# Softmax aggregation over a graph: pairs of edge groups on 84-node spans, with the one-hot as the stationary operand

### Which function is being tuned?

```python
def _softmax_aggregate(msg, dst, n):
    m = jax.ops.segment_max(msg, dst, num_segments=n)
    ex = jnp.exp(msg - m[dst])
    denom = jax.ops.segment_sum(ex, dst, num_segments=n)
    alpha = ex / denom[dst]
    return jax.ops.segment_sum(msg * alpha, dst, num_segments=n)

def _genconv(x, src, dst, W1, b1, g, be, W2, b2):
    n = x.shape[0]
    msg = jax.nn.relu(x[src]) + EPS_MSG
    out = _softmax_aggregate(msg, dst, n) + x
    h = out @ W1 + b1
    mu = h.mean(axis=0)
    var = h.var(axis=0)
    h = (h - mu) * jax.lax.rsqrt(var + EPS_BN) * g + be
    h = jax.nn.relu(h)
    return h @ W2 + b2
...
for i in range(3):
    x = _genconv(x, src, dst, W1[i], b1[i], gamma[i], beta[i], W2[i], b2[i])
    x = jax.nn.relu(x)
...
e = jax.nn.relu(ea @ ew.T)
...
agg = jax.ops.segment_sum(e, dst, num_segments=x.shape[0])
...
e2 = jax.nn.relu(e2 @ few.T + feb)
```

### What does the change do?

Two groups make a pair, whose targets lie in a span of 84 nodes; the offsets of the odd group are counted from the start of the even one (before the edge layers this is undone). In the softmax layers the one-hot (84 wide, not padded) becomes the stationary side and the gathered rows with their exponentials, 256 columns (320 in the first layer, with the edge attributes), the moving side. The sums come out with nodes on partitions; ScalarE copies them, TensorE transposes them once per pair, and VectorE goes on as before, on 84 columns. The exponential, the multiply, the one-hot, the attribute load and the term's store are done once per pair; the last pair's exponential and multiply are split in halves. The gathers stay eight per pair, one for each 128 edges.

```diff
...
+            hot = [flat[:, b * 2 * J * WW:(b + 1) * 2 * J * WW].rearrange("p (t w) -> p t w", w=WW) for b in range(SLOTS)]
...
             def pool(e, S):
                 def step(i):
-                    summed(e, S, i - RING)
-                    gathers(e, S, i, msg_table, msg, layer)
-                pipeline(e, NG, RING, RING, 0, step)
+                    summed(e, S, i - SLOTS)
+                    wait(e, S("idx"), i)
+                    begin(e, S)
+                    for h in range(2):
+                        s = 2 * (i.off % SLOTS) + h
+                        for j in range(J):
+                            e.indirect_dma_start(out=msg[:, s, j, :], out_offset=None, in_=msg_table,
+                                                 in_offset=bass.IndirectOffsetOnAxis(ap=idx_ring[:, s, j:j + 1], axis=0)
+                                                 ).then_inc(S(f"gather{layer}_{s}"), 16)
+                pipeline(e, NPAIR, SLOTS, SLOTS, 0, step)
...
+                        for h, (lo, hi) in enumerate(parts):
+                            landed(i, h)
+                            if len(parts) == 1:
+                                landed(i, 1)
+                            e.activation(pair_rows[:, b, lo:hi, D:2 * D], pair_rows[:, b, lo:hi, 0:D], ACT.Exp,
+                                         bias=negc[:, :]).then_inc(S("exp"), 2 // len(parts))
...
+                    if (i - 1).inside(NPAIR):
+                        k = i - 1
+                        wait(e, S("sums"), k)
+                        wait(e, S("turned"), k - 2)
+                        e.activation(by_node[k.off % 2], ps[k.off % 2][0:WW, 0:wide], ACT.Copy).then_inc(S("by_node"), 1)
...
-                    for n, rows in enumerate((ex, msg)):
-                        for j in range(J):
-                            ins = e.matmul(bank[:, n * P:(n + 1) * P], rows[:, s, j, :], onehot[:, s, j, :],
-                                           start=(j == 0), stop=(j == J - 1))
...
+                            for t in range(lo, hi):
+                                ins = e.matmul(bank[0:WW, 0:wide], hot[b][:, t, :], pair_rows[:, b, t, 0:wide],
+                                               start=(t == 0), stop=(t == 2 * J - 1))
...
+                        e.transpose(to[:, 0:WW], rows[:, D:2 * D], ident[0:WW, 0:WW])
+                        ins = e.transpose(to[:, WW:2 * WW], rows[:, 0:D], ident[0:WW, 0:WW])
+                        if attr:
+                            ins = e.transpose(to[0:HALF, 2 * WW:3 * WW], rows[:, 2 * D:wide], ident[0:WW, 0:WW])
+                        ins.then_inc(S("turned"), 1)
...
+                    to = rel[:, pair_of(i), :].rearrange("p g j -> p (g j)").rearrange("p (j o) -> p j o", o=1).broadcast_to([P, 2 * J, WW])
+                    at = iota_w[:, :].rearrange("p (o w) -> p o w", o=1).broadcast_to([P, 2 * J, WW])
+                    e.tensor_tensor(hot[i.off % SLOTS], to, at, ALU.is_equal).then_inc(S("onehot"), 1)
...
+                            m = pair_rows[:, b, lo:hi, 0:D]
+                            e.scalar_tensor_tensor(out=m, in0=m, scalar=EPS_MSG, in1=pair_rows[:, b, lo:hi, D:2 * D], op0=ALU.add,
+                                                   op1=ALU.mult).then_inc(S("mexp"), 2 // len(parts))
...
+                        ins = e.tensor_tensor(sums[b][:, :, 0:WW], sums[b - 1][:, :, bass.ds(by, WW)], new, ALU.add)
+                        ins.then_inc(S("acc"), 1)
...
+                        e.reciprocal(aggr[b], sums[b][:, 0, 0:WW]).then_inc(S("over"), 1)
...
```

More of the change, by code:

```diff
@@ L34 @@
 W = P // 3
-NP = N + W
+WW = 2 * W
+NP = N + WW
 GT = NG // 2
 RING = 8
+NPAIR, SLOTS = NG // 2, RING // 2
 EPS_MSG, EPS = 1e-7, 1e-5
@@ L101, in gnn_kernel @@
         h_table = dram("h_table", [N, ROW])
-        h_parts = dram("h_parts", [NP, 3, ROW], BF16)
+        h_parts = dram("h_parts", [N + W, 3, ROW], BF16)
         e0_few = dram("e0_few", [NG, P, GE])
@@ L132, in gnn_kernel @@
         starts = sb("starts", [1, NG], I32)
-        shifts = sb("shifts", [1, NG], I32)
+        shifts = sb("shifts", [1, NPAIR], I32)
         slot = ring[:, :, :, :].rearrange("p s j c -> p s (j c)")
@@ L141, in gnn_kernel @@
         ident = sb("ident", [P, P])
-        iota_w = sb("iota_w", [P, W])
+        iota_w = sb("iota_w", [P, WW])
+        pair_step = sb("pair_step", [P, NPAIR])
         iota_p = sb("iota_p", [P, 1])
@@ L153, in gnn_kernel @@
         cmax = sb("cmax", [P, NCH])
-        small = sb("small", [P, 16])
+        small = sb("small", [P, 20])
         row = sb("row", [1, 2, NG])
@@ L225, in setup_pool @@
             e.memset(Z0[:, :], 0.0).then_inc(S("zeros"), 1)
-            e.memset(onehot[:, :, :, :], 0.0).then_inc(S("zeros"), 1)
-            e.wait_ge(S("zeros"), 3)
+            e.wait_ge(S("zeros"), 2)
+        odd_rel = rel[:, :, :].rearrange("p (t k) j -> p t k j", k=2)[:, :, 1, :]
+        steps_of_pairs = pair_step[:, :].rearrange("p (t o) -> p t o", o=1).broadcast_to([P, NPAIR, J])
         def setup_dve(e, S):
@@ L259, in setup_dve @@
             e.sem_inc(S("worst"), 1)
+            then(e.tensor_tensor(pair_step[:, :], start_f[:, 1:NG:2], start_f[:, 0:NG:2], ALU.subtract))
+            then(e.tensor_tensor(odd_rel, odd_rel, steps_of_pairs, ALU.add))
             e.wait_ge(S("starts"), 16)
@@ L268, in setup_dve @@
             then(e.tensor_scalar(small[0:1, 14:15], small[0:1, 14:15], float(W), None, ALU.mult))
-            then(e.tensor_scalar(row[:, 1, :], row[:, 1, :], float(W), 0.0, ALU.min, ALU.max))
-            then(e.tensor_copy(shifts[:, :], row[:, 1, :]))
+            then(e.tensor_reduce(small[0:1, 16:17], row[:, 1, 1:NG:2], AX, ALU.max))
+            then(e.tensor_scalar(small[0:1, 16:17], small[0:1, 16:17], -1.0, None, ALU.add))
+            then(e.memset(row[:, 1, 0:1], 0.0))
+            then(e.tensor_tensor(row[:, 1, 2:NG:2], row[:, 0, 2:NG:2], row[:, 0, 0:NG - 2:2], ALU.subtract))
+            then(e.tensor_scalar(row[:, 1, 0:NG:2], row[:, 1, 0:NG:2], float(WW), 0.0, ALU.min, ALU.max))
+            then(e.tensor_copy(shifts[:, :], row[:, 1, 0:NG:2]))
             e.wait_ge(S("worst_row"), 1)
             then(e.tensor_reduce(small[0:1, 15:16], ps[0][0:1, 0:P], AX, ALU.max))
-            then(e.tensor_reduce(small[0:1, 9:10], small[0:1, 13:16], AX, ALU.max))
+            then(e.tensor_reduce(small[0:1, 9:10], small[0:1, 13:17], AX, ALU.max))
             then(e.tensor_scalar(small[0:1, 10:11], small[0:1, 9:10], float(W), None, ALU.is_ge))
@@ L742, in edges_phase @@
             both = attr or term
[L743 to L752, removed]
+            late = 3
@@ new lines, in edges_phase @@
+            eaT = [work[:, b, :] for b in range(4)]
+            pair_rows = ring[:, :, :, :].rearrange("p (b k) j c -> p b (k j) c", k=2)
+            er = [pair_rows[:, b, :, 2 * D:2 * D + HALF] for b in range(SLOTS)]
+            term_out = [spare[:, 2 * b:2 * b + 2, :] for b in range(2)]
+            wide = 2 * D + HALF if attr else 2 * D
+            flat = onehot[:, :, :, :].rearrange("p s j w -> p (s j w)")
+            hot = [flat[:, b * 2 * J * WW:(b + 1) * 2 * J * WW].rearrange("p (t w) -> p t w", w=WW) for b in range(SLOTS)]
@@ new lines, in edges_phase, with halves @@
+            at = SLOTS * 2 * J * WW
+            sums = [flat[:, at + b * 4 * WW:at + (b + 1) * 4 * WW].rearrange("p (k w) -> p k w", k=2) for b in range(SLOTS)]
+            by_node = [work[0:WW, 4 + b, 0:wide] for b in range(2)]
+            aggr = [work[:, 4 + b // 2, 336 + b % 2 * WW:336 + (b % 2 + 1) * WW] for b in range(SLOTS)]
+            LASTPAIR = NPAIR - 1
+            def halves(i):
+                return [(0, J), (J, 2 * J)] if i.base is None and i.off == LASTPAIR else [(0, 2 * J)]
@@ L754, in chunk @@
+            def chunk(t, at):
                 t = t - at
-                return t - BEHIND if t.off % RING == 0 and (t.base is not None or 0 <= t.off - BEHIND < NHC * RING) else None
+                c = t - BEHIND // 2
+                return c if t.off % SLOTS == 0 and (t.base is not None or 0 <= c.off < NHC * SLOTS) else None
             def part(c):
-                return slice(c.times(31), c.times(31) + HC) if c.base is None else bass.ds(c.times(31), HC)
+                return slice(c.times(62), c.times(62) + HC) if c.base is None else bass.ds(c.times(62), HC)
@@ L760, in summed, with pair_of @@
+            def pair_of(i):
+                return bass.ds(i.times(2), 2)
             def summed(e, S, k):
                 if k.base is not None or k.off >= 0:
[L763 to L769, removed]
                     wait(e, S("sums"), k)
@@ L775, in step @@
                     def step(i):
-                        if i.inside(NG):
-                            attributes_used(e, S, i - 4)
+                        if i.inside(NPAIR):
+                            wait(e, S("e0"), i - 4)
                             begin(e, S)
[L779 to L784, removed]
```

(199 more changed lines are left out.)

33 lines of the change are left out of this document (5 added, 28 removed).

### Where does the old version spend its time?

How to read it: one execution, slowest core, us unless ns; L and a number is a source line. 1 busy time by engine, 2 the same in 40 slices (tenths; PEclk the granted TensorE clock), 3 DMA queues, 4 the chain that set the end, 5 groups by cost and what they waited for, 6 DMA issues and landing times. The chain is left out here.

```text
span 4769.8 us, 94143 instructions
## 1 busy us (share of the span) xinstructions
PE 3459.2 (73%) x23470; PEld 2935.5 (62%) x23470; DVE 2346.0 (49%) x6854; ACT 1518.8 (32%) x3483; POOL 3383.0 (71%) x3493
## 2 busy tenths in 40 slices
PE   4777777776677777777655555555577988999897
PEld 4666666665666666666555555555565776777775
DVE  5444444445344443444433333333375766776775
ACT  3111111113222222222411111111254555555555
POOL 4777777774777777777477777777447777777771
PEclk9999999998998888898887777878788999999999
DMA  4222222222444444444211111111236655655562
GB/s 123 77 78 77 78 77 78 77 78 64 121 127 122 122 122 121 122 121 125 73 52 52 52 52 52 51 52 52 67 114 170 160 157 155 160 161 159 158 161 77
DMA packets 339973, 488.39 MB, mean 102 GB/s; under 512 B 110365, under 2 KB 228512, under 8 KB 339734
## 3 DMA queue, kind: packets, MB, share of 16 engines
q0 software_dynamic: 119808, 245.58, 19.0%
q1 hardware_dynamic: 219281, 238.30, 16.5%
q10 hardware_dynamic: 770, 3.20, 0.3%
HBM read 403.96 MB, written 82.79 MB: 102 GB/s over the span
## 5 line engine op out<-in xcount | busy, mean ns | idle before, releaser
L712 POOL DMA_INDIRECT ring<-msg_table,idx_ring x2496 | 2470.1, 990 | 820.5 <-issue 697.6
L840 PE MATMUL ps<-onehot,ring 128*128 128x128 f32 x9984 | 1513.3, 314 | 1015.7 <-DVE ring L914 935.6
L840 PEld LDWEIGHTS ps<-onehot,ring 128*128 128x128 f32 x9984 | 1389.0, 223 | 1181.7 <-DVE ring L914 784.3
L808 ACT ACTIVATE ring<-ring,negc 128x512 f32<-128x512 f32 x624 | 450.1, 721 | 2564.0 <-DMA ring<-msg_table,idx_ring 2564.0
L914 DVE SCALAR_TENSOR_TENSOR ring<-ring 128x512 f32<-128x512 f32 x624 | 432.4, 693 | 1486.6 <-ACT ring L808 1486.6
L712 POOL DMA_INDIRECT ring<-h_table,idx_ring x832 | 835.4, 1004 | 262.8 <-issue 235.7
L1331 PE MATMUL ps<-ident,ring 128*128 128x128 f32 x1664 | 257.6, 278 | 135.8 <-DMA ring<-h_table,idx_ring 132.3
L1368 PEld LDWEIGHTS ps<-mats,work 128*128 128x128 f32 x1664 | 218.4, 191 | 100.8 <-issue 99.1
L1331 PEld LDWEIGHTS ps<-ident,ring 128*128 128x128 f32 x1664 | 186.0, 141 | 152.2 <-issue 105.5
L735 DVE TENSOR_TENSOR onehot<-rel,iota_w 128x168 f32<-128x168 f32 (+1 forms) x832 | 274.6, 330 | 9.2 <-issue 0.3
L941 DVE RECIPROCAL work<-work 128x42 f32<-128x42 f32 x624 | 253.9, 407 | 0.2
(11 more groups left out here) (178 smaller groups left out, 4175.7 us busy)
## 6 DMA issues: line engine op xcount, KB each, us to landing
work<-in_edge_attr SPq DMA_DIRECT2D x416, 128.0 KB
e_few<-spare SPq DMA_DIRECT2D x208, 256.0 KB
xT<-e_few SPq DMA_DIRECT2D x208, 256.0 KB
ring<-msg_table,idx_ring POOLq DMA_INDIRECT x2496, 2.5
spare<-rel_rows SPq DMA_DIRECT2D x208, 126.0 KB
ring<-h_table,idx_ring POOLq DMA_INDIRECT x832
window<-h_parts SPq DMA_DIRECT2D x624, 15.8 KB
h_parts<-ring SPq DMA_DIRECT2D x25, 252.0 KB
```

What stands on the lines that cost most here:

```text
L712: e.indirect_dma_start(out=dst[:, s, j, :], out_offset=None, in_=table, in_offset=bass.IndirectOffsetOnAxis(ap=idx_ring[:, s, j:j + 1], ax ...
L808: e.activation(ex[:, i.off % RING, :, :], msg[:, i.off % RING, :, :], ACT.Exp, bias=negc[:, :]).then_inc(S("exp"), 1)
L840: ins = e.matmul(bank[:, n * P:(n + 1) * P], rows[:, s, j, :], onehot[:, s, j, :], start=(j == 0), stop=(j == J - 1))
```

### What were the times without the change?

| engine | busy us | share of the span |
|---|---|---|
| TensorE, matmuls | 3459.2 | 73% |
| TensorE, weight loads | 2935.5 | 62% |
| GpSimd | 3383.0 | 71% |
| VectorE | 2346.0 | 49% |
| ScalarE | 1518.8 | 32% |

### Did it help?

Change in run time: +0.83%.

The changed kernel takes 4811.3 us (median of 8 runs, 4806.75 to 4818.26), the kernel before 4771.82 us beside it: a ratio of 1.0083, 95% interval 1.0072 to 1.0094, so it is about 40 us slower. The profiled execution of the changed kernel spans 4811.0 us.

A forecast was written before the change was run, and what follows sets the result against it. The prediction took GpSimd's gathers as the bound, with a floor of about 0.96 + 0.30 = 1.26 us each. Its terms: 4771 - 40 + 15 + 5 = 4751, less some 6, gives 4745 us, between 4690 and 4860.

The forecast's parts named there:

- GpSimd's gathers set the pace: Softmax layers: all 2496 gathers stay, so halving TensorE's weight loads and the small VectorE operations buys nothing directly.
- A gather is held to the end of an operation that runs at its start: Softmax layers: a gather seems held until the VectorE multiply ends; its excess is the overlap less about 0.12 us.
- The second layer gets back some 40 of its 66 us: Second softmax layer: the pair's multiply begins just after a gather's start, ends near the next; 40 of 66 us won.
- The wider one-hot build costs some 15 us in the first two layers: First two softmax layers: the longer one-hot build on VectorE, now 672 elements wide, costs some 15 us.
- The third layer loses its excess (-6 us): Third softmax layer: some 6 us of the gathers' excess time goes away.
- The 15 us that were said to be there to win: Third softmax layer: at most about 15 us to win if its gathers fall to the floor of about 1.26 us.
- The other side: Softmax layers: longer multiply holds a gather about 1.1 us per pair, 115 us a layer, about 4860 us for one; slower 0.33.
- Longer drains, 5 us: Softmax layers: the longer drains (copy, transposes) cost 5 us in all.

### Why was the prediction wrong?

I forecast 4745 us, a gain of about 0.5%; the changed kernel took 4811.3 against 4771.82 us, a loss of 0.8%. The main cause: an indirect gather on GpSimd that begins while VectorE runs an operation with two inputs in SBUF is held until about that operation's end (it takes longer by the overlap less about 0.12 us), and the change replaced a 0.33-us one-hot build per group by a 0.81-us one per pair that lies across a gather's start in the first and third softmax layers. In most pairs of the first layer the build's record even begins up to 0.17 us behind the gather's start, and it holds the gather all the same. The time by which gathers were held grew by 42.1 us and the span by 41.2: the builds' part rose from 3 to 111 us, and the multiplies' part fell from 78 to 17. With only the second input of the build moved to PSUM in these two layers, same size and order, the kernel took 4694.39 us, 2.1% less than the 4792.64 us of the kernel before beside it, and its span was 117 us shorter than that of the changed kernel (4694.1 and 4811.0), whose trace is of another occasion; less the held time both spans are 4682.1 us.

- **GpSimd's gathers set the pace, so less work for TensorE and fewer VectorE operations buy nothing: right.** Spans less the held time (what the gathers of the three layers take beyond 0.955 us each) are 4682.9 us before and 4682.1 after, with 570 us of weight-load time and 139 us of VectorE work gone.
- **A gather is held to the end of an operation that runs at its start, less about 0.12 us: right, and exact.** Take the multiplies of the kernel before and the builds of the changed one that began over 0.06 us ahead of a gather and ended over 0.2 us behind its start: the time from the gather's start to the operation's end, less the gather's excess over 0.955 us, has a median of 0.124 us (230 multiplies) and 0.133 us (111 builds), and nine in ten lie between 0.12 and 0.14.
- **The second layer gets back some 40 of its 66 us: right, but too small.** It got back 62.3 (63.6 to 1.3): the pair's multiply begins just behind a gather's start and ends with the next, as forecast, and the build falls between two starts. The forecast had no working for where the multiply would begin, and its margin was small, so this was in part luck: in the second layer it begins about 0.05 us behind a gather's start, while in the first some 20 of the 104 began ahead of one and held it by 0.5 to 1.05 us.
- **The wider one-hot build costs some 15 us in the first two layers: this is the step that failed.** The build was priced at about 0.07 us per pair (15 us over 208 pairs), in the first and second layer. It cost 0.2 us in the second, 46 us in the third (priced at nothing), where it stands across a start in 102 of the 104 pairs for about 0.45 us each, and 64 us in the first, in 93 pairs. The sequence of VectorE's operations behind the multiply, with their lengths, gives where the build falls; the forecast gave the multiply a place between two starts and the build none.
- **The third layer loses its excess (-6 us): wrong for the same reason**, it went from 10.4 to 46.2. The 15 us that were said to be there to win came from a stretch that held 5.6 us of the pause ahead of the layer.
- **The other side, a longer multiply that catches a gather's start, 115 us a layer: not the one that happened.** Multiplies of the changed kernel held gathers for 16 us in the first layer and under 1 us in the others. It was the right mechanism on the wrong operation.
- **Longer drains, 5 us: not seen.** The three breaks behind the softmax layers sum to 298.9 us before and 296.9 after.

The Trainium skill, SBUF — State Buffer, section "Who interferes with whom", says that a VectorE instruction with two SBUF inputs contends with a GpSimd instruction that reads SBUF, and that one with at most one SBUF input does not, as long as it is outside VectorE's two-port performance modes; the traces agree (third layer, 94 builds with one input in PSUM across a start: less than 0.1 us in all; 102 with both in SBUF: 45.9 us). The same section of the Trainium skill reports that a probe's `tensor_tensor` did not stall a DMA of GpSimd; for the indirect gathers here it did, by up to 0.83 us, and the measurement decides.

What stays open: the kernel before took 4771.8 us beside the changed kernel and 4792.6 beside the experiments, and no trace shows it there. With a 0.47-us copy put ahead of the exponential of its second layer alone, its first and third layer lost 19.6 and 18.6 us there against 12.7 and 10.4, with exponentials that start 0.05 us later behind the gathers; that fits the same mechanism for 15 of the 21 us, but the rest was not traced.

### What carries over to other kernels?

When GpSimd's gathers set the pace, do not count the work saved on other engines; lay the VectorE operations with two SBUF inputs on a time axis between two gather starts, because each one that stands across a start costs its remaining length less about 0.12 us. Making such operations fewer and longer raises the price of one that catches a start, here to 0.45 us (third layer) and up to 0.83 us (first). A small constant operand moved to a free PSUM bank takes an operation out of this contest at the same length, 0.79 us for the build either way.

### What did the runs show of the hardware that was not expected?

- Only the start of a gather is exposed. A 1.23-us multiply that begins 0.05 us behind a gather's start leaves it at 0.95 us, and is itself not longer for it (a median of 1.226 us for the 239 that begin up to 0.1 us behind a start, 1.224 to 1.227 where they begin 0.1 to 1.0 us behind one). With the build issued right behind the multiply, the 134 builds that began over 0.03 us ahead of a gather's start held it by 0.66 us on average, and the 133 that began later, up to 0.06 us behind it, held nothing.
- Directly behind a reciprocal that is still running, the build held gathers even when its record begins up to 0.17 us behind the gather's start (first layer: 1.70 us for a gather at 602.82, with the build at 602.91). This is most of the first layer's loss: 63 of its 93 held builds, 47.4 of their 64.2 us. Neither the reciprocal nor the place alone holds anything: with one input of the build in PSUM the reciprocal ran at 86 gather starts of the first layer, 62 of them with the build's record up to 0.17 us behind, for less than 0.1 us. Why a build that is not yet recorded as running holds the gather was not tried.
